# First routing with other waits and order, its last turn inside the attention, padding zeros by two queues, paired stores of block results

### Which function is being tuned?

```python
x = x + _L0_attn_ref(_layernorm(x), ...)     # lightning attention, 16 heads of 16
x = x + _L0_ffn_ref(_layernorm(x), ...)
x = x + _L1_attn_ref(_layernorm(x), ...)     # RMSNorm, rope, 16 query heads of 128, causal softmax
x = x + _L1_ffn_ref(_layernorm(x), ...)      # top 2 of 16 experts and shared ones

def _L0_ffn_ref(hidden_states, gate_weight, gate_up_proj, down_proj):
    ...
    probs = jax.nn.softmax(x @ gate_weight.T)
    top_vals, top_idx = jax.lax.top_k(probs, TOP_K)          # 8 of 32
    renorm = top_vals / jnp.clip(jnp.sum(top_vals, axis=-1, keepdims=True), 1e-12)
    cum = jnp.cumsum(renorm, axis=-1)
    num_keep = jnp.minimum(jnp.sum((cum < THRESHOLD).astype(jnp.int32), axis=-1) + 1, TOP_K)
    active = jnp.arange(TOP_K)[None, :] < num_keep[:, None]
    rw = top_vals * active.astype(top_vals.dtype)
    rw = rw / jnp.clip(jnp.sum(rw, axis=-1, keepdims=True), 1e-12)
    combine = jnp.sum(jax.nn.one_hot(top_idx, NUM_EXPERTS, dtype=rw.dtype) * rw[..., None], axis=1)
    ...  # per expert: out += (silu(g) * u) @ w_d.T * combine[:, e]
```

### What was edited?

Routing inside the attention: the wait for the scatters that still read a rows buffer moves from GpSimd (ahead of the inverse deviation) to VectorE (ahead of the normalised rows), with one semaphore per buffer. TensorE's rank matmuls move from the end of a step to the next step, behind the output projection. On VectorE the statistics of a later step come before the router's low part, and `divide` comes before the copy of v. Six small VectorE operations per turn go. The spare rows are two fixed sets, used in turn.

The last two tiles are routed at the end of `lightning_phase`, and their inverse deviation is issued before the scatters of the two tiles before them; only their scatters are left to `first_experts`. The 32 blocks of zeros are written by two queues, sync and ScalarE, 16 each. Block results are stored in pairs from a ring of 8. `find_results` takes one tile every four blocks, 32 times, and not four tiles every four blocks, 8 times.

```diff
-    def inverse_deviation(self, pool, n, reused=True):
-
-        nc = self.nc
-        if reused:
-            pool.wait_ge(self.scattered, 16 * K0 * self.T * (n - 1))
+    def inverse_deviation(self, pool, n):
         pool.wait_ge(self.var_ready, n + 1)
         pool.sem_inc(self.apart, 1)
-        nc.gpsimd.tensor_scalar(self.veps[:], self.mv[:, :, 1], LN_EPS, None, ALU.add).then_inc(self.pool_chain, 1)
+        self.nc.gpsimd.tensor_scalar(self.veps[:], self.mv[:, :, 1], LN_EPS, None, ALU.add).then_inc(self.pool_chain, 1)
         pool.wait_ge(self.pool_chain, n + 1)
-        nc.gpsimd.tensor_tensor(self.rstd[:], self.veps[:], self.w["minus_half"][:, 0:self.T], ALU.pow).then_inc(self.rstd_ready, 1)
-
-    def normalise(self, dve, n, b, x):
+        self.nc.gpsimd.tensor_tensor(self.rstd[:], self.veps[:], self.w["minus_half"][:, 0:self.T], ALU.pow).then_inc(self.rstd_ready, 1)
+
+    def normalise(self, dve, n, b, x, turns):
+
         dve.wait_ge(self.rstd_ready, n + 1)
+        if turns is not None:
+            dve.wait_ge(self.scattered[b], 16 * K0 * self.T * turns)
         for k in range(self.T):
             self.nc.vector.tensor_scalar(self.rows[:, b, k, 0:C], x[:, k], self.mv[:, k, 0:1], self.rstd[:, k:k + 1],
                                          ALU.subtract, ALU.mult).then_inc(self.rows_ready, 1)
...
-            chain.add(nc.vector.tensor_copy(cum[:, 1 - a, :, 0:d], cum[:, a, :, 0:d]))
-            chain.add(nc.vector.tensor_tensor(cum[:, 1 - a, :, d:8], cum[:, a, :, d:8], cum[:, a, :, 0:8 - d], ALU.add))
+            chain.add(nc.vector.tensor_tensor(cum[:, 1 - a, :, 4:], cum[:, a, :, 4:], cum[:, a, :, 4 - d:12 - d], ALU.add))
             chain.wait()
...
-        chain.add(nc.vector.tensor_scalar(self.active[:, :, 1:8], self.cum[:, 1, :, 0:7], THRESHOLD, None, ALU.is_lt))
-        chain.wait()
-        chain.add(nc.vector.tensor_tensor(self.kept[:], self.top[:], self.active[:], ALU.mult))
-        chain.add(nc.vector.tensor_scalar(self.found[:], self.active[:], -NOT_KEPT, NOT_KEPT, ALU.mult, ALU.add))
-        chain.wait()
-        chain.add(nc.vector.tensor_tensor(self.found[:], self.found[:], self.kept[:], ALU.add))
+        chain.add(nc.vector.tensor_scalar(self.dropped[:, :, 1:8], self.cum[:, 1, :, 4:11], THRESHOLD, NOT_KEPT, ALU.is_ge, ALU.mult))
+        chain.wait()
+        chain.add(nc.vector.scalar_tensor_tensor(self.kept[:], self.dropped[:], 0.0, self.top[:], ALU.is_equal, ALU.mult))
+        chain.wait()
+        chain.add(nc.vector.tensor_tensor(self.found[:], self.dropped[:], self.kept[:], ALU.add))
         chain.add(nc.vector.reduce_sum(self.tsum[:], self.kept[:], AX.X))
         chain.wait()
         chain.add(nc.vector.tensor_scalar(self.tsum[:], self.tsum[:], 1e-12, None, ALU.max))
...
-        nc.vector.tensor_tensor(self.chosen_bf[:], replaced, probs, ALU.not_equal).then_inc(self.chosen_ready, 1)
-        chain.add(nc.vector.tensor_tensor(self.chosen[:], replaced, probs, ALU.not_equal))
-        chain.wait()
+        nc.vector.tensor_tensor(self.chosen[:], replaced, probs, ALU.not_equal).then_inc(self.chosen_ready, 1)
+        dve.wait_ge(self.chosen_ready, n + 1)
...
-    EACH_PLACES = 4
+    EACH_PLACES, PLACES_EVERY = 1, 4
...
-    y = sb("y", [P, RING, C])
+    y = sb("y", [P, RESULTS, C])
...
+    def pad(queue, odd):
+
+        queue.wait_ge(ends_ready, 1)
+        for e in range(odd, E0, 2):
+            row = queue.value_load(end_rows[0:1, e:e + 1], min_val=0, max_val=E0 * REGION0 - P)
+            queue.dma_start(rows_by_expert[bass.ds(row, P), :], zeros[:, 0:WIDTH]).then_inc(padded[odd], 16)
 
...
-        def store(b):
-            sp.wait_ge(y_ready, b + 1)
-            sp.dma_start(results_by_expert[(b + 1) * P:(b + 2) * P, :], y[:, b % RING]).then_inc(y_stored[b % RING], 16)
+        def store(pair):
+            b = 2 * pair
+            sp.wait_ge(y_ready, b + 2)
+            sp.dma_start(results_by_expert[(b + 1) * P:(b + 3) * P, :].rearrange("(n p) c -> p n c", p=P),
+                         y[:, b % RESULTS:b % RESULTS + 2]).then_inc(y_stored[pair % PAIRS], 16)
 
         for done in used:
             sp.sem_clear(done)
-        sp.wait_ge(ends_ready, 1)
-        for e in range(E0):
-            row = sp.value_load(end_rows[0:1, e:e + 1], min_val=0, max_val=E0 * REGION0 - P)
-            sp.dma_start(rows_by_expert[bass.ds(row, P), :], zeros[:, 0:WIDTH]).then_inc(padded, 16)
+        pad(sp, 0)
         sp.wait_ge(table_ready, 1)
-        sp.wait_ge(padded, 16 * E0)
-        sp.wait_ge(routing.scattered, 16 * K0 * NT)
+        for odd in range(2):
+            sp.wait_ge(padded[odd], 16 * E0 // 2)
+        for n in range(2):
+            sp.wait_ge(routing.scattered[n], 16 * K0 * NT // 2)
         for b in range(BLOCKS0):
             load(b)
-            if b >= LAG:
-                store(b - LAG)
-        for b in range(BLOCKS0 - LAG, BLOCKS0):
-            store(b)
-        for r in range(RING):
-            sp.wait_ge(y_stored[r], 16 * len(range(r, BLOCKS0, RING)))
+            if b >= LAG and b % 2:
+                store((b - LAG) // 2)
+        for pair in range((BLOCKS0 - LAG) // 2, BLOCKS0 // 2):
+            store(pair)
+        for r in range(PAIRS):
+            sp.wait_ge(y_stored[r], 16 * len(range(r, BLOCKS0 // 2, PAIRS)))
         sp.wait_ge(zeroed, 16 * (NT // 4))
...
-        routing.inverse_deviation(pool, LAST)
         for k in range(routing.T):
             routing.scatter(pool, LAST, B, k, rows_by_expert)
...
-        routing.high(act, LAST, banks[0])
-        routing.exps(act, LAST)
+        pad(act, 1)
...
-            if b >= RING:
-                dve.wait_ge(y_stored[b % RING], 16 * (b // RING))
-            nc.vector.tensor_copy(y[:, b % RING], y_banks[b % 2][:, 0:C]).then_inc(y_ready, 1)
+            if b >= RESULTS:
+                dve.wait_ge(y_stored[b // 2 % PAIRS], 16 * (b // RESULTS))
+            nc.vector.tensor_copy(y[:, b % RESULTS], y_banks[b % 2][:, 0:C]).then_inc(y_ready, 1)
...
-        routing.statistics(dve, LAST, xlast)
-        routing.normalise(dve, LAST, B, xlast)
-        routing.low(dve, LAST, banks[0])
-        routing.shift(dve, LAST, banks[2])
-        routing.divide(dve, LAST)
-        routing.running_shares(dve)
-        routing.keep_by_share(dve)
-        routing.choose(dve, LAST, B)
-        routing.place(dve, LAST, B, banks[3])
         find_blocks()
         make_table()
...
-            if i >= RESULTS_AT and (i - RESULTS_AT) % 4 == 0 and (i - RESULTS_AT) // 4 < NT // EACH_PLACES:
-                find_results((i - RESULTS_AT) // 4)
+            if i >= RESULTS_AT and (i - RESULTS_AT) % PLACES_EVERY == 0 and (i - RESULTS_AT) // PLACES_EVERY < NT // EACH_PLACES:
+                find_results((i - RESULTS_AT) // PLACES_EVERY)
...
-                    routing.inverse_deviation(pool, t - 1, reused=not isinstance(t, int) or t >= 3)
+                    routing.inverse_deviation(pool, t - 1)
...
                 step(2 * i + PEELED + 1, 1, i + PEELED // 2 + 2)
             step(STEPS - 2, 0, STEPS // 2, look=False)
             step(STEPS - 1, 1, None, adds=False, look=False)
+            routing.inverse_deviation(pool, STEPS - 1)
             for k in range(routing.T):
                 routing.scatter(pool, STEPS - 2, 0, k, rows_by_expert)
...
                 if not first:
                     project_out(t - 1, 1 - u)
+                if not isinstance(t, int) or t >= 2:
+                    routing.ranks(pe, t - 2, proj_banks[0])
                 scores(t, u, 1, 0)
...
-                if not first:
-                    routing.ranks(pe, t - 1, proj_banks[0])
...
             project_out(STEPS - 1, 1)
+            routing.ranks(pe, STEPS - 2, proj_banks[0])
+            pe.wait_ge(routing.ranks_read, STEPS - 1)
+            routing.transposes(pe, STEPS - 1, 1, proj_banks[0])
+            pe.wait_ge(routing.shifted_ready, STEPS - 1)
+            routing.logits(pe, STEPS - 1, proj_banks[1])
+            routing.ranks(pe, STEPS - 1, proj_banks[0])
...
+            routing.high(act, STEPS - 1, proj_banks[0])
+            routing.exps(act, STEPS - 1)
...
-                    routing.normalise(dve, t - 1, 1 - u, xout[:, 1 - u])
+                    routing.normalise(dve, t - 1, 1 - u, xout[:, 1 - u], turns)
                 weigh(t, 2, range(GROUPS), first)
                 weigh(t, 3, range(GROUPS), first)
+                if look:
+                    statistics(t + 2, u, loads)
                 if not first:
                     routing.low(dve, t - 1, proj_banks[0])
-                if look:
-                    statistics(t + 2, u, loads)
                 dve.wait_ge(high_o_ready, t + 1)
                 low_of(oT[1], o_banks[u], oT[0]).then_inc(o_copied, 1)
                 if not first:
                     routing.shift(dve, t - 1, proj_banks[1])
+                if not first:
+                    routing.divide(dve, t - 1)
                 if more:
                     copy_v(t, 1 - u)
```

(71 more changed lines are left out.)

### Where does the old version spend its time?

One profiled execution on the slowest core, in us unless ns is written; L12 is line 12 of the kernel. 1 busy time (PEld: TensorE's weight loads), 2 busy tenths in 40 slices (PEclk: granted clock), 3 DMA queues, 4 the chain that ended last, 5 costly groups with the idle time before them and its releaser, 6 DMA issues. The chain is left out here.

```text
span 2658.0 us, 55354 instructions
## 1 busy us (share of the span) xinstructions
PE 2123.6 (80%) x14820; PEld 1829.2 (69%) x14820; DVE 1704.7 (64%) x4711; ACT 1154.1 (43%) x3713; POOL 1052.0 (40%) x1237
## 2 busy tenths in 40 slices
PE   5577777518889999728988888898888899569988
PEld 4456655407677777517887878787878788469977
DVE  5476767623554444337777778787877777576656
ACT  2111111004334444326666666666666666544422
POOL 3265666641111111175555555555545530230054
PEclk8777877758889999959999999999999999879989
DMA  9877666235545555553222222222222210433354
GB/s 319 302 279 264 241 244 238 103 121 152 148 133 168 166 169 165 175 114 49 42 51 54 53 54 53 50 52 49 52 50 50 51 33 17 140 116 114 117 182 144
DMA packets 222497, 337.13 MB, mean 127 GB/s; under 512 B 27707, under 2 KB 156347, under 8 KB 221115
## 3 DMA queue, kind: packets, MB, share of 16 engines
q1 hardware_dynamic: 168691, 241.20, 27.8%
q0 software_dynamic: 53504, 92.32, 14.5%
HBM read 139.68 MB, written 193.74 MB: 125 GB/s over the span
## 5 line engine op out<-in xcount | busy, mean ns | idle before, releaser
L1803 ACT ACTIVATE ga_probs<-bank,ga_bias 128x128 f32<-128x128 f32 (+1 forms) x512 | 215.3, 434 | 244.3 <-DVE ga_bias L1942 243.9
L320 POOL DMA_INDIRECT first_rows_by_expert<-rf_rows,rf_idx x256 | 250.7, 979 | 95.6 <-issue 80.6
L449 PE MATMUL bank<-gu,fe_xT 128*128 x1152 | 266.9, 355 | 7.9 <-issue 6.5
L449 PEld LDWEIGHTS bank<-gu,fe_xT 128*128 128x128 f32 x1152 | 187.2, 194 | 90.4 <-issue 88.7
L1572 POOL DMA_INDIRECT ga_even_sum<-first_results_by_expert,ga_places_now x128 | 223.8, 1748 | 63.9 <-issue 36.6
L432 POOL COPY fe_weight<-fe_xb 128x1 f32 x288 | 55.8, 194 | 468.4 <-DMA fe_xb<-first_rows_by_expert 399.0
L531 DVE SCALAR_TENSOR_TENSOR fe_gated<-fe_silu,fe_weight,bank 128x96 f32<-128x96 f32 x288 | 90.6, 314 | 228.8 <-PE bank L457 155.5
L1665 PE MATMUL bank<-ga_kr,ga_q 128*128 128x128 f32 (+1 forms) x1024 | 213.4, 332 | 18.2 <-issue 13.1
L1572 POOL DMA_INDIRECT ga_odd_sum<-first_results_by_expert,ga_places_now x128 | 193.5, 1512 | 39.0 <-issue 37.2
L1811 ACT ACTIVATE ga_probs<-ga_probs,ga_rinv 128x128 f32<-128x128 f32 (+1 forms) x512 | 207.9, 467 | 0.0
L1349 POOL DMA_INDIRECT rows_by_expert<-ro_rows,ro_idx x64 | 64.6, 1010 | 322.5 <-DVE ro_idx L1325 307.9
(11 more groups left out here) (364 smaller groups left out, 6735.3 us busy)
## 6 DMA issues: line engine op xcount, KB each, us to landing
rows_by_expert<-zeros SPq DMA_DIRECT2D x8, 9472.0 KB, 35.2
fe_xb<-first_rows_by_expert SPq DMA_DIRECT2D x288, 144.0 KB, 2.2
first_results_by_expert<-fe_y SPq DMA_DIRECT2D x288, 128.0 KB, 2.2
ex_xb<-rows_by_expert SPq DMA_DIRECT2D x80, 128.0 KB, 2.0
results_by_expert<-ex_y SPq DMA_DIRECT2D x80, 128.0 KB, 1.7
gu<-in_gu SPq DMA_DIRECT2D x1, 6144.0 KB, 22.1
gu<-in_gu SPq DMA_DIRECT2D x4, 1408.0 KB, 10.2
first_rows_by_expert<-zeros SPq DMA_DIRECT2D x33, 144.0 KB, 1.8
```

The lines of the kernel that those rows point to most:

```text
L320: self.nc.gpsimd.indirect_dma_start(out=by_expert[:, :], out_offset=bass.IndirectOffsetOnAxis(ap=self.idx[:, b, k, s:s + 1], axis=0), in_= ...
L449: last = nc.tensor.matmul(gu_banks[b % 2][:, 0:GU0], xT[:, b % TURNED, k, :], w["gu"][:, bass.ds(e, 1), k, :], start=(k == 0), stop=(k == ...
L1803: last = nc.scalar.activation(probs[:, r, c], s[:, c], ACT.Exp, bias=bias[:, r, tile:tile + 1], accum_out=rsum[:, r, tile:tile + 1])
```

### How fast was the old version?

| | us |
|---|---|
| median of 3 runs (lowest to highest) | 2657.97 (2652.48 to 2663.27) |
| the profiled execution's time | 2659.76 |
| its span | 2658.0 |
| PE busy | 2123.6 (80%) |
| DVE busy | 1704.7 (64%) |
| ACT busy | 1154.1 (43%) |
| POOL busy | 1052.0 (40%) |

### What was predicted before the run?

VectorE was to pace the attention, with little slack on GpSimd, and TensorE the experts. Attention -38, passage -30 and experts -16 us sum to -84 us, from 2658 to about 2575 us, range 2540 to 2610.

### What happened to the run time?

Run time went down by 3.2%.

The changed kernel takes 2575.74 us (median of 4 runs, 2570.69 to 2577.71), against 2660.62 us of before on the same chip: a ratio of 0.9675, 95% interval 0.9649 to 0.9701. That is the 2575 us of the prediction. Its three terms are another matter. The traces are cut here at three events: the first and last result of the attention (`x_first`), the first load of a block (`fe_xb`) and the last copy of a block's result (`fe_y`).

What follows compares the result with a forecast made beforehand.

Steps and rivals of the forecast that it cites:

- three terms: Changes ahead of 1120 us: attention -38 us, passage -30 us, experts -16 us; the rest stays.
- The passage, forecast at -30 us: Last attention scatter to first block load: routing under GpSimd's scatters, zeros on two queues in 18.8 us, loads about 573.
- The experts, forecast at -16 us: First experts: 32 small pieces of places cost perhaps 12 us against 28 us for eight; paired stores add nothing.
- paired stores change nothing, since TensorE sets the pace: First experts: storing block results in pairs gains nothing, because TensorE sets the pace.
- The smaller pieces of places: First experts: 32 pieces, about 1.3 us each, fit partly between blocks: perhaps 12 us against 28 us, -16 us.
- The attention, forecast at -38 us: Attention steps of some 30 us: TensorE works through its wait, VectorE sets the pace, 2.5 to 3 us less over 15 steps.
- The prediction's way to a slower kernel: Scatter landing and pace hold attention steps back 5 us, 32 pieces each stall TensorE 2 us: about 2680 us; slower 0.02.

### Why the total was met although two of its three terms were wrong

The main cause of the 85 us is not where the prediction put most of it. By the two traces the first experts gave 44.2 us, the passage to them 27.0 us and the attention 4.5 us; the rest lies in stretches that the diff does not touch. Of the experts' 44.2 us the stores in pairs gave 26.5 and the smaller pieces of places 16.2, each by putting it back alone.

**The passage, forecast at -30 us, is right in mechanism and nearly in size (-27.0 us).** The prediction said that the last routing would run under GpSimd's scatters, and that two queues would halve the time of the zeros. The last routing ended 10.5 us before the expert phase began, so none of the 16 us that it took alone before (546.8 to 562.9 us) stood alone any more. The zeros begin at 542.3 us and both queues are done by 566.6 us; before, one queue needed 37.5 us. The one part that was off: a queue took 1.3 to 1.4 us per block of zeros with two of them at work, 22.35 / 16 us, against 37.5 / 32 = 1.17 us alone, so the zeros took 22 us and not 18.8.

**The experts, forecast at -16 us, gave -44.2 us. The step that failed is "paired stores change nothing, since TensorE sets the pace".** TensorE's busy share of over 90% was taken for the limit. With single stores put back on the sync queue, the ring of 8 results kept, the kernel took 2606 us, not 2576, and the experts 26.5 us more. Part of the cause is the time that the sync queue needs to issue. It had hardly any slack before: load, store, load, store, every 1.60 us, with 1.2 us between a store and the next load, and TensorE, at 1.64 us per block, stood 11 us in all before weight loads whose block had not landed. One store for two blocks takes the queue to 2.66 us for two, and the blocks to 1.52 us, and that wait is gone; with single stores it came back, 14.3 us. The Trainium skill's page "DMA: Bandwidth & Descriptors", section "Rules for kernel authors", says that spreading DMAs over several issuing engines brings no bandwidth and only saves the issuing sequencer's time; by that rule the single stores moved to ScalarE's queue should have kept the gain where issue time was the whole of it. They gave 10 of the 26.5 us back (2593 us) and ended TensorE's waits for loads, so issue time on the sync queue is shown as part of the cause. How large a part stays open: a block of a quiet stretch then took 1.63 us, hardly less than the 1.64 us of the kernel before. The remaining 16 us, a longer gap before TensorE's gate and up matmuls, have no shown cause; ScalarE's added issues and the doubled number of stores are both possible.

**The smaller pieces of places, the whole of the -16 us forecast, were right in their sum:** with eight pieces of four tiles put back the kernel took 2593 us and its experts 16.2 us more. Each side was 4 to 5 us dearer than forecast (32 us for eight large pieces and not 28, 210 - 127 x 1.52 = 17 us for 32 small ones and not 12), so that the difference came out is in part luck. Together 26.5 and 16.2 make 42.7 of the 44.2 us.

**The attention, forecast at -38 us, gave -4.5 us. The step that failed is that TensorE, given work in place of its wait, would do everything else as fast as before.** The waits did go: 34.6 to 6.6 us for the rank matmuls in 250 us, GpSimd's 25.7 us for landed scatters, VectorE's 11.2 us for v. But the prediction left out TensorE's granted clock. Before, it was 0.76 over the attention; after, 0.71, and the same 2930 matmuls were busy for 364 us instead of 323. A step now lasts 27 to 28 us at a clock of 0.75 or above and 30 to 31 us at 0.67 to 0.73, and the changed kernel mostly alternates between the two. The forecast, some 30 us less 2.5 to 3, was a step of the faster kind.

That the order of the work is not the cause was shown by adding a wait. With TensorE made to wait, ahead of the output projection, for what the rank matmuls behind it need anyway, the kernel took 2558 us (ratio 0.963 to before, against 0.9675), its attention 434.1 us at a clock of 0.77. Within that one kernel a step of the same instructions took 30.6 us at a clock of 0.67 and 27.4 us at 0.81. With the rank matmuls put back where they had been, the attention took 431.5 us at 0.78, 2562 us in all. So the other edits of the attention are worth 27 us, 11 short of the forecast, and moving the ranks gave 22.6 us of that away again. Which way an edit tips the clock could not be read off the waits: putting VectorE's statistics back behind the router's low part, an edit of order alone, held nearly every step at 0.67 and cost 17 us, of which some 5 are a longer wait of VectorE for landed scatters.

The Trainium skill's page "TensorE: Matmul & The Clock Gate", section "HAM oscillation — how this bites in real kernels", blames idle gaps of TensorE for lost clock. The fall of the clock at the end of the added wait agrees. The time does not follow: a kernel with a gap of nearly 4 us in each step had the higher mean clock and was faster than the one whose gap was filled. What TensorE did around the gap differs. With the gap, the projection and the scores ran packed behind it, and the clock was full again after some 7 us. Without it, the projection ran early, thin score work with small gaps followed, and the clock stayed at its lower level, 1.2 of 2.4 GHz, for 10 us of work that VectorE waits for. That this packing is the reason is argued from the windows of one step of each kernel and not shown; only the gap itself was tried.

The prediction's way to a slower kernel, attention steps held back 5 us each by landing scatters and TensorE held 2 us by each of the 32 small pieces, did not come: VectorE waited for scatters for 3.0 us in all, and the pieces cost 17 / 32 = 0.5 us each. Its price was also added up too low: 15 x 5 and 32 x 2 - 12 us on top of 2575 make 2702 us, not 2680.

The total was met by luck: two misses of 33 and 28 us had opposite signs, and the 3 us missing in the passage and the 10 us that came in untouched stretches did little more.

### What carries over to other kernels?

An engine at 90% is not the only limit: look at the timeline of the queue that feeds it, and where its instructions follow each other at a fixed distance with no wait, it has no slack either. Then move the work off that queue as a test: here that gave back only 10 of 26.5 us, so a full queue alone does not prove the whole cause. Where TensorE's clock stands between its two levels, a removed wait is worth what the clock leaves of it; compare TensorE's busy time for the same matmuls before and after, and try the wait put back. Check a sum by stretches, even when its total fits.

### What did the runs show of the hardware?

- TensorE's clock in a loop of fixed work settled into patterns that a small edit changes: most steps at 0.81 (27.1 to 27.7 us, ranks at the end of a step), nearly all at 0.67 (30 to 31 us, statistics behind the low part), or alternating between 0.75 and 0.67 (the changed kernel); a run could change from one to the other in the middle with the same instructions (0.67 and then 0.81 with the added wait).
- A sync queue that reads a row number from SBUF and issues one load and one store needs 1.60 us for it (before, and with single stores put back); two loads and one store need 2.66 us (the changed kernel).
- Two queues issuing blocks of zeros at the same time took 1.3 to 1.4 us for each of them, where one alone took 1.17 us. GpSimd's scatters ran beside them in both kernels.
